# Attention's values in two halves around the second scores, and TensorE's weighted sums in two halves by their reads

## The chip, the cores and the metric

The kernel runs on one core of a Trainium2 chip. The metric is device microseconds of one execution; the time of a kernel is the median of its runs.

## The reference

Four blocks work on 1024 tokens (4 images of 16 x 16) of 192 channels, in float32, each with a norm in front and its input added behind. Block A is a mixture of 8 experts of which each token takes two, with a shared gated layer beside it. B is a mixture of which each token takes one expert. C is attention with 12 heads over the 256 positions of an image. D is again a mixture with two experts for each token.

```
# C, attention
attn  = q * scale @ k^T + rel_h + rel_w         # 48 (image, head) pairs, 256 x 256 each
probs = softmax(attn, axis=-1)
x     = x + (probs @ v) @ proj_w + proj_b
# A and D, the sum over two experts of each token
x     = x + weight[0] * y[expert 0] + weight[1] * y[expert 1]
```

## The kernel before

All instructions are written out by hand for each engine, with semaphores between the engines; each engine takes its own in the order in which they stand in the program.

**Attention.** The loop has 12 steps of four heads each (`STEPS`, `HEADS_A_STEP`); three steps make an image. In step k TensorE computes for the four heads of step k + 1 the scores that only serve to find the maxima (`scores`, two calls of two heads, line 1092), and for the heads of step k the transposed scores with the maximum taken off (`scores_across`, line 1115), in turn: scores, transposed scores, scores, transposed scores. Behind them it does `values(k - 1)` (line 1128): the product of the exponentials of step k - 1 with `v_pad`, two key blocks of 128 by four heads, into one PSUM bank (`o_bank`), in 8 matmuls (each float32 matmul stands as two instructions in the trace). In steps 4, 7 and 10 the projection of an image stands ahead of the values (`project`, line 1137), and a wait for its sum behind them. Last come the transposes of the maxima of step k + 1 (`maxima_across`, line 1102).

ScalarE does the exponentials (line 757). VectorE does, in step k, in this order: `turn_sums(k - 2)` (line 1497), the first maximum of step k + 1 (line 1487), `over_sums(k - 2)`, the second maximum, `widen(k - 2)` (line 1505) and `normalise(k - 2)` (line 1512), the third and fourth maximum, in steps 6 and 9 a `norm_group` of stage D (line 1226), in steps 4, 7 and 10 the `add` behind the projection (line 1517), and `less_max(k + 1)` (line 1493), which waits for the transposes. `normalise` reads the values' bank, so `values(s)` waits by `c_norm` for `normalise(s - 1)` before it writes that bank again.

**The weighted sums.** Behind the experts of A and D, SP reads the results back from `y_rows` (`load_results`, line 415): for each of four groups of two tiles one read into `gather1` and one into `gather2`, eight reads on one queue, both of a group raising the same semaphore `back[g]`. TensorE sums them with diagonal matrices of the weights (`mix`, line 999), four matmuls a group, after one wait for both reads; VectorE adds the sum to `x` (`combine`, line 1410). In D the first group is summed by VectorE alone (lines 1417 and 1421).

Of the kernel before, what the change touches and what calls it, by code (L numbers as in the profile page):

```python
# [25 lines left out]
HEADS, HD = 12, 16  # L26
PAIRS = HEADS // 2
GROUP = 2
GROUPS = NT // GROUP
HW = SIDE * SIDE  # L30
HALF = TOKENS // 2
QT = HW // P
# [12 lines left out]
HEADS_A_STEP = 4  # L45
STEPS = BATCH * HEADS // HEADS_A_STEP
# [3 lines left out]
def build(nc, a, out):  # L50
# [5 lines left out]
    with ExitStack() as ctx:  # L56
        def sb(name, shape, dt=f32):
            return ctx.enter_context(nc.sbuf_tensor(name, shape, dt))[(slice(None),) * len(shape)]

        def sem(name):  # L60
            return ctx.enter_context(nc.semaphore(name))
# [3 lines left out]
        y_rows = nc.dram_tensor("y_rows", [1 + 2 * TOKENS + TILES_A * P, C], f32, kind="Internal").ap()  # L65
# [7 lines left out]
        gather1 = xn  # L73
        gather2 = sb("gather2", [P, NT, C])
# [130 lines left out]
        v_pad = carve(arena, P, QT, HEADS, 32)  # L205
        probst = [carve(arena, P, QT, HW) for _ in range(HEADS)]
# [58 lines left out]
        A = Stage("A", 1e-6, 2, TILES_A, FA, fc1, fc1_bias, fc2, fc2_bias, tile_w_a, tile_out_a, gate[0], P, slice(REST, P))  # L265
        B = Stage("B", 1e-5, 1, TILES_B, FB, w1, w1_bias, w2, w2_bias, tile_w_bd, tile_out_bd, gate[1], CH, slice(0, CH + 1))
        D = Stage("D", 1e-5, 2, TILES_D, FB, w1, w1_bias, w2, w2_bias, tile_w_bd, tile_out_bd, gate[2], CH, slice(0, CH + 1))
        Cn = Norm("C", 1e-6)

        def in_buffer(tiles, u):  # L270

            return (tiles - u + DEPTH - 1) // DEPTH

        def moved(s, j):

            u = j % DEPTH
            earlier = {"A": (), "B": (A,), "D": (A, B)}[s.name]
            return 16 * (sum(in_buffer(e.tiles, u) for e in earlier) + j // DEPTH + 1)

        back = [sem(f"back{g}") for g in range(GROUPS)]  # L280
        back_before = {"A": 1, "B": 3, "D": 4}

        pad_row, zeros_ready, consts, ones_row = (sem(n) for n in ("pad_row", "zeros_ready", "consts", "ones_row"))
        shared_in, shared_out_in, shared_gate_ps, shared_up_ps, shared_gelu, shared_hid, shared_y_ps, shared_added, shared_biased = (
# [32 lines left out]
        def values_at(s):  # L317

            return (s_banks[2] if s == STEPS - 1 else o_bank)[:, 0:HW]
# [17 lines left out]
        def _(sp):  # L337
# [57 lines left out]
            def by_token(rows, k, g):  # L395

                first = 1 + k * TOKENS + g * GROUP * P
                return rows[first:first + GROUP * P, :].rearrange("(t p) c -> p t c", p=P)
# [10 lines left out]
            def load_results(s):  # L409

                for u in range(DEPTH):
                    sp.wait_ge(stored[u], moved(s, DEPTH * (in_buffer(s.tiles, u) - 1) + u))
                for g in range(GROUPS):
                    for k in range(s.choices):
                        sp.dma_start((gather1, gather2)[k][:, g * GROUP:(g + 1) * GROUP, :],
                                     by_token(y_rows, k, g)).then_inc(back[g], 16)

            store_xn(A)
            load_beside_experts()
# [351 lines left out]
        def _(pe):  # L771
# [221 lines left out]

            def mix(s, g):

                pe.wait_ge(back[g], 16 * (back_before[s.name] + s.choices))
                for t in range(g * GROUP, (g + 1) * GROUP):
                    for k, rows in enumerate((gather1, gather2)):
                        last = pe.matmul(bank[2 + g][:, (t % GROUP) * C:(t % GROUP + 1) * C], diagonal[:, k * NT + t, :], rows[:, t, :],
                                         start=(t % GROUP == 0 and k == 0 and (s is D or g == 0)), stop=(k == 1 and t % GROUP == 1),  # L1000
                                         skip_group_check=True)
                last.then_inc(mixed_ps, 1)
# [80 lines left out]
            def scores(s, p):  # L1083
                if p == 0:
                    pe.wait_ge(c_aug[s % RING], 64 * (s // RING + 1))
                first = HEADS_A_STEP * s + 2 * p
                if first + 1 >= 3:
                    pe.wait_ge(c_max, first - 1)
                for n in range(QT):
                    for h in range(2):  # L1090
                        rows = slice(64 * h, 64 * h + 3 * HD)
                        last = pe.matmul(s_banks[(first + h) % 3][:, n * HW:(n + 1) * HW], q_ring[s % RING][rows, p, n * P:(n + 1) * P],  # L1092
                                         k_ring[s % RING][rows, p, :], start=True, stop=True)
                        if n == QT - 1:
                            last.then_inc(c_s_ps, 1)
# [9 lines left out]
            def scores_across(s, p):  # L1105
                pe.wait_ge(c_less, s + 1)
                first = HEADS_A_STEP * s + 2 * p
                if first == 2:
                    pe.wait_ge(c_v, 4)
                if first + 1 >= 3:  # L1110
                    pe.wait_ge(c_exp, first - 1)
                for k in range(QT):
                    for h in range(2):
                        rows = slice(64 * h, 64 * h + 3 * HD + 1)
                        last = pe.matmul(t_banks[(first + h) % 3][:, k * HW:(k + 1) * HW], k_ring[s % RING][rows, p, k * P:(k + 1) * P],  # L1115
                                         q_less[s % 2][rows, p, :], start=True, stop=True)
                        if k == QT - 1:
                            last.then_inc(c_t_ps, 1)

            def values(s):  # L1120

                pe.wait_ge(c_exp, HEADS_A_STEP * (s + 1))
                pe.wait_ge(c_v_pad, s // 3 + 1)
                if 1 <= s < STEPS - 1:
                    pe.wait_ge(c_norm, s)
                for k in range(QT):
                    for j in range(4):
                        last = pe.matmul(values_at(s)[32 * j:32 * j + 32, :],  # L1128
                                         v_pad[:, k, 4 * (s % 3) + j, :], probst[(4 * s + j) % HEADS][:, k, :],
                                         start=(k == 0), stop=(k == QT - 1), skip_group_check=True)  # L1130
                last.then_inc(c_o_ps, 1)

            def project(b):
                pe.wait_ge(c_norm, 3 * b + 3)
# [11 lines left out]
            value_block(3)  # L1146
            maxima_across(0)
            for k in range(STEPS):
                for p in range(2):
                    if k + 1 < STEPS:  # L1150
                        scores(k + 1, p)
                    scores_across(k, p)
                if k >= 4 and k % 3 == 1:
                    project(k // 3 - 1)
                if k >= 1:
                    values(k - 1)
                if k >= 4 and k % 3 == 1:
                    pe.wait_ge(c_added, k // 3)
                if k + 1 < STEPS:
                    maxima_across(k + 1)  # L1160

            values(STEPS - 1)
            pe.wait_ge(D.gate_in, 32)
            turn(D, 0)
            turn(D, 1)
# [31 lines left out]
        def _(dve):  # L1197
            steps = [0]

            def link(ins):  # L1200
                steps[0] += 1
                ins.then_inc(dve_step, 1)
                dve.wait_ge(dve_step, steps[0])
# [198 lines left out]
            def combine(s, g):  # L1402
                ts = range(g * GROUP, (g + 1) * GROUP)
                by_tensor = s.choices == 2 and g in BY_TENSOR[s.name]
                if not by_tensor:
                    dve.wait_ge(back[g], 16 * (back_before[s.name] + s.choices))
                if by_tensor:
                    group = slice(ts[0], ts[-1] + 1)
                    dve.wait_ge(mixed_ps, mixed(s, g))
                    dve.tensor_tensor(x[:, group, :], x[:, group, :], bank[2 + g][:, 0:GROUP * C].rearrange("p (n c) -> p n c", n=GROUP),  # L1410
                                      ALU.add).then_inc(s.combined, 1)
                elif s.choices == 1:
                    group = slice(ts[0], ts[-1] + 1)
                    dve.tensor_tensor(x[:, group, :], x[:, group, :], gather1[:, group, :], ALU.add).then_inc(s.combined, 1)
                else:
                    for t in ts:
                        last = dve.scalar_tensor_tensor(x[:, t, :], gather1[:, t, :], weight[0][:, t:t + 1], x[:, t, :],
                                                        ALU.mult, ALU.add)
                    link(last)
                    for t in ts:  # L1420
                        last = dve.scalar_tensor_tensor(x[:, t, :], gather2[:, t, :], weight[1][:, t:t + 1], x[:, t, :],
                                                        ALU.mult, ALU.add)
                    last.then_inc(s.combined, 1)
                dve.wait_ge(s.combined, g + 1)
# [198 lines left out]
```

## Time and profile before

| | us |
|---|---|
| median of 3 runs | 476.86 |
| lowest, highest | 476.61, 479.43 |
| the profiled execution | 478.49 |
| its span | 476.8 |
| TensorE busy in it | 455.9 |
| VectorE busy | 293.3 |
| ScalarE busy | 235.8 |

The profiled execution is one of its own, with its own time; the span runs from its first instruction to its last. The mean granted clock of TensorE over it was 0.985 of full speed (2.4 GHz).

### The profile page before, as it was taken

To read this page: it belongs to the slowest core of one execution; us is meant where nothing else is said; L and a number is where in the kernel's file an instruction comes from. 1 tells how busy PE (TensorE), PEld (TensorE's weight loads), DVE (VectorE), ACT (ScalarE), POOL (GpSimd) and SP (SyncE) were. 2 spreads that over 40 slices of the span, in tenths; PEclk is the share of its full clock that TensorE was granted. 3 is DMA by queue.
4 is the path that set the end of the run, shared out by engine and by line. 5 is a ranking of instruction groups with operands and counts; after the bars stand their busy time and mean duration, and the time that the engine had idled before them with its cause. 6 is when DMAs were issued, how large, how long until landed. Compare 5 with 4: busy or idle time off the path is not lost.

```text
span 476.8 us, 18835 instructions
## 1 busy us (share of the span) xinstructions
PE 455.9 (96%) x7554; PEld 381.3 (80%) x7554; DVE 293.3 (62%) x882; ACT 235.8 (49%) x718; POOL 147.0 (31%) x187
## 2 busy tenths in 40 slices
PE   6999999999998999999998999998989999999997
PEld 6535888888988999999577667765888999999996
DVE  5285677775567565636334786895576556565643
ACT  1313777667021878773440433242203977777730
POOL 4523355563224144322700000110004335353320
PEclk9999999999999999999999999998978999999999
DMA  7993365764571111113254599931201011111106
GB/s 238 302 289 111 97 186 173 210 179 119 180 260 38 29 37 47 36 34 106 67 165 122 186 273 260 254 103 34 67 0 45 28 47 45 44 47 45 36 29 198
DMA packets 50688, 56.86 MB, mean 119 GB/s; under 512 B 6439, under 2 KB 43945, under 8 KB 50602
## 3 DMA queue, kind: packets, MB, share of 16 engines
q1 hardware_dynamic: 44378, 44.54, 32.7%
q0 software_dynamic: 4992, 10.23, 7.8%
q8 instruction: 61, 1.00, 0.8%
q10 hardware_dynamic: 1232, 0.89, 0.6%
q14 instruction: 25, 0.20, 0.1%
HBM read 42.66 MB, written 12.98 MB: 117 GB/s over the span
## 4 chain that ended last, share of the span: by engine, by line
PE 83%; DVE 10%; DMA 3%; issue 2%; ACT 1%; DVEq 1%; POOL 1%; SPq 0%; POOLq 0%
PE bank L895 17%; PE bank L871 13%; PE bank L880 8%; PE bank L790 7%; PE bank L1092 5%; PE bank L1115 4%; PE bank L780 4%; PE bank L1128 3%; PE bank L940 3%; PE bank L982 2%; PE bank L783 2%; PE bank L1137 2%; PE bank L1022 2%; PE bank L1043 2%; PE bank L1102 1%
## 5 line engine op out<-in xcount | busy, mean ns | idle before, releaser
L671 ACT ACTIVATE hidt<-bank,tile_bias 128x64 f32<-128x64 f32 x544 | 117.5, 346 | 51.2 <-PE bank L880 50.9
L562 POOL DMA_INDIRECT y_rows<-gather,back_row_of x52 | 59.0, 1134 | 123.1 <-DVE gather L1374 120.0
L897 PE MATMUL bank<-arena,hidt 128*64 128x192 f32 x384 | 67.5, 327 | 0.0
L895 PE MATMUL bank<-w,hidt 128*64 x384 | 67.5, 327 | 0.0
L790 PE MATMUL bank<-ident 128*128 128x128 f32 x466 | 63.2, 297 | 3.9 <-POOL token_at L523 3.9
L871 PEld LDWEIGHTS bank<-xt,arena 128*64 128x64 f32 x1856 | 60.5, 138 | 4.7 <-DVE xt L1353 2.4
L790 PEld LDWEIGHTS bank<-ident 128*128 128x128 f32 x466 | 60.0, 210 | 4.5 <-POOL token_at L523 3.9
L871 PE MATMUL bank<-xt,arena 128*64 128x64 f32 x1856 | 61.7, 222 | 1.7 <-DVE xt L1353 1.1
L552 POOL DMA_INDIRECT gather<-x_rows,row_of x52 | 51.6, 993 | 32.6 <-issue 18.4
L1342 DVE COPY arena<-w 128x768 f32 (+1 forms) x128 | 51.3, 463 | 13.6 <-issue 10.7
L895 PEld LDWEIGHTS bank<-w,hidt 128*64 128x64 f32 x384 | 51.5, 137 | 6.3 <-issue 0.3
L757 ACT ACTIVATE arena<-bank 128x512 f32<-128x512 f32 x48 | 26.0, 594 | 56.1 <-PE bank L1115 56.1
L1374 DVE TENSOR_TENSOR gather<-bank,w_bias 64x192 f32<-64x192 f32 x64 | 22.7, 355 | 49.5 <-PE bank L897 48.9
L897 PEld LDWEIGHTS bank<-arena,hidt 128*64 128x64 f32 x384 | 51.5, 137 | 0.0
L683 ACT ACTIVATE arena<-w 128x1152 f32 x32 | 37.9, 1185 | 10.2 <-DVE expert_of L1313 9.2
L880 PE MATMUL bank<-xt,arena 64*64 64x64 f32 x1856 | 36.9, 222 | 0.0
L1487 DVE TENSOR_REDUCE arena<-bank 128x2 f32<-128x512 f32 x48 | 31.3, 678 | 6.4 <-PE bank L1092 6.3
L880 PEld LDWEIGHTS bank<-xt,arena 64*64 64x64 f32 x1856 | 31.1, 134 | 3.1 <-issue 0.3
L897 PE MATMUL bank<-xn,hidt 128*64 128x192 f32 x160 | 29.3, 327 | 0.0
L895 PE MATMUL bank<-arena,hidt 128*64 x160 | 29.2, 327 | 0.0
L1092 PE MATMUL bank<-arena 48*128 48x256 f32 x192 | 27.2, 402 | 1.7 <-DVE arena L1487 1.2
L1115 PE MATMUL bank<-arena 49*128 49x256 f32 x192 | 25.6, 384 | 1.6 <-DVE arena L1493 0.8
(190 smaller groups left out, 766.1 us busy)
## 6 DMA issues: line engine op xcount, KB each, us to landing
w<-in_w_b SPq DMA_DIRECT2D x8, 576.0 KB
w<-in_w_d SPq DMA_DIRECT2D x8, 576.0 KB, 7.8
x_rows<-xn SPq DMA_DIRECT2D x20, 192.0 KB, 2.5
arena<-in_fc SPq DMA_DIRECT2D x8, 384.0 KB, 6.9
w<-in_w_b SPq DMA_DIRECT2D x8, 384.0 KB
w<-in_w_d SPq DMA_DIRECT2D x8, 384.0 KB, 5.3
xn<-y_rows SPq DMA_DIRECT2D x12, 192.0 KB, 3.3
q_rows<-w SPq DMA_DIRECT2D x3, 768.0 KB, 4.3
```

The lines of the kernel that those rows point to most:

```text
L552: pool.indirect_dma_start(out=xs[u], out_offset=None, in_=x_rows, in_offset=bass.IndirectOffsetOnAxis(row_of[:, j:j + 1], 0)).then_inc(til ...
L562: pool.indirect_dma_start(out=y_rows, out_offset=bass.IndirectOffsetOnAxis(back_row_of[:, j:j + 1], 0), in_=y[u], in_offset=None).then_inc ...
L671: last = act.activation(hidt[u][:, n * per + k, own], h_ps[u][n][:, k * P + half * SEG:k * P + (half + 1) * SEG], ACT.Gelu, bias=tile_bias ...
L683: act.activation(s.tile_out[j % 2], s.w_out[:, ds(e, 1), :, :].rearrange("p o k c -> p (o k) c"), ACT.Copy).then_inc(tile_out_in, 1)
L790: pe.matmul(scratch[:, 0:P], ident[:, :], ident[:, :], start=True, stop=True)
L871: pe.matmul(h_ps[u][n][g * SEG:(g + 1) * SEG, k * P + half * SEG:k * P + (half + 1) * SEG], s.tile_w[u][half][0][:, f:f + SEG], xt[u][:, 0 ...
L880: last = pe.matmul(h_ps[u][n][g * SEG:(g + 1) * SEG, k * P + half * SEG:k * P + (half + 1) * SEG], s.tile_w[u][half][1][rows, f:f + SEG], ...
L895: pe.matmul(y_banks[u][0:SEG, 0:C], hidt[u][:, k, 0:SEG], s.w_out[:, ds(e, 1), k, :], start=(k == 0), stop=(k == s.chunks - 1))
L897: last = pe.matmul(y_banks[u][SEG:P, 0:C], hidt[u][:, k, SEG:P], s.tile_out[u][:, k, :], start=(k == 0), stop=(k == s.chunks - 1))
L1092: last = pe.matmul(s_banks[(first + h) % 3][:, n * HW:(n + 1) * HW], q_ring[s % RING][rows, p, n * P:(n + 1) * P], k_ring[s % RING][rows, ...
L1115: last = pe.matmul(t_banks[(first + h) % 3][:, k * HW:(k + 1) * HW], k_ring[s % RING][rows, p, k * P:(k + 1) * P], q_less[s % 2][rows, p, ...
L1342: dve.tensor_copy(s.tile_w[u][half][c], s.w_in[c][:, ds(e, 1), :].rearrange("p o f -> p (o f)"))
```

## The change

`values(s)` becomes `values(s, k)`, one call for each key block of 128. All waits stand in the first call, and `c_o_ps` is raised in the second. In the loop the first call moves ahead of the second `scores`; the second stays where the whole stood. `mix` waits for the two reads of a group apart, each with a semaphore of its own, and does both tiles of `gather1` and then both of `gather2`. `combine`, where VectorE sums by itself, waits for the second read behind its work on the first. SP's reads raise the two semaphores; their order is as before. VectorE's order in the attention loop is as before.

```diff
+        second_back = [sem(f"second_back{g}") for g in range(GROUPS)]
+        back_at = {"A": 2, "B": 3, "D": 4}
+        second_back_at = {"A": 1, "D": 2}
...
-                                     by_token(y_rows, k, g)).then_inc(back[g], 16)
+                                     by_token(y_rows, k, g)).then_inc((back, second_back)[k][g], 16)
...
             def mix(s, g):
-                pe.wait_ge(back[g], 16 * (back_before[s.name] + s.choices))
-                for t in range(g * GROUP, (g + 1) * GROUP):
-                    for k, rows in enumerate((gather1, gather2)):
+                for k, rows in enumerate((gather1, gather2)):
+                    if k == 0:
+                        pe.wait_ge(back[g], 16 * back_at[s.name])
+                    else:
+                        pe.wait_ge(second_back[g], 16 * second_back_at[s.name])
+                    for t in range(g * GROUP, (g + 1) * GROUP):
...
-            def values(s):
-
-                pe.wait_ge(c_exp, HEADS_A_STEP * (s + 1))
-                pe.wait_ge(c_v_pad, s // 3 + 1)
-                if 1 <= s < STEPS - 1:
-                    pe.wait_ge(c_norm, s)
-                for k in range(QT):
-                    for j in range(4):
...
+            def values(s, k):
+
+                if k == 0:
+                    pe.wait_ge(c_exp, HEADS_A_STEP * (s + 1))
+                    pe.wait_ge(c_v_pad, s // 3 + 1)
+                    if 1 <= s < STEPS - 1:
+                        pe.wait_ge(c_norm, s)
+                for j in range(4):
...
+                if k == QT - 1:
+                    last.then_inc(c_o_ps, 1)
...
             for k in range(STEPS):
-                for p in range(2):
-                    if k + 1 < STEPS:
-                        scores(k + 1, p)
-                    scores_across(k, p)
+                if k + 1 < STEPS:
+                    scores(k + 1, 0)
+                scores_across(k, 0)
+                if k >= 1:
+                    values(k - 1, 0)
+                if k + 1 < STEPS:
+                    scores(k + 1, 1)
+                scores_across(k, 1)
                 if k >= 4 and k % 3 == 1:
                     project(k // 3 - 1)
                 if k >= 1:
-                    values(k - 1)
+                    values(k - 1, 1)
...
                 if not by_tensor:
-                    dve.wait_ge(back[g], 16 * (back_before[s.name] + s.choices))
+                    dve.wait_ge(back[g], 16 * back_at[s.name])
...
                     link(last)
+                    dve.wait_ge(second_back[g], 16 * second_back_at[s.name])
```

## Rows read from the trace of the kernel before

**Rows 1.** The page: the chain that ended last, by engine.
```profile
PE 83%; DVE 10%; DMA 3%; issue 2%; ACT 1%; DVEq 1%; POOL 1%; SPq 0%; POOLq 0%
```

**Rows 2.** Timeline, step 3: start, duration, engine, line, operation, count, idle before.
```profile
276.71 1.14 PE L1092 MATMUL bank<-arena 48*128 48x256 f32 x8
276.82 0.69 DVE L1493 TENSOR_TENSOR arena<-arena,bank 128x512 f32<-128x512 f32 x1 [1.01 <-PE bank L1102]
...
277.68 1.03 PE L1115 MATMUL bank<-arena 49*128 49x256 f32 x8
277.88 0.69 DVE L1487 TENSOR_REDUCE arena<-bank 128x2 f32<-128x512 f32 x1
...
278.62 0.73 PEld L1092 LDWEIGHTS bank<-arena 48*128 48x128 f32 x8 [0.32 <-DVE arena L1487]
...
279.59 1.03 PE L1115 MATMUL bank<-arena 49*128 49x256 f32 x8
279.63 0.42 DVE L1512 TENSOR_TENSOR arena<-bank,arena 128x256 f32<-128x256 f32 x1
279.97 1.28 DVE L1487 TENSOR_REDUCE arena<-bank 128x2 f32<-128x512 f32 x2
...
280.55 1.07 PE L1128 MATMUL bank<-arena 128*32 128x256 f32 x16
...
281.56 0.66 PE L1102 MATMUL bank<-ident,arena 128*128 128x128 f32 x4
...
282.14 1.14 PE L1092 MATMUL bank<-arena 48*128 48x256 f32 x8
```

**Rows 3.** Timeline, step 10, which has a projection.
```profile
319.01 1.13 PE L1092 MATMUL bank<-arena 48*128 48x256 f32 x8
...
322.85 2.22 PE L1137 MATMUL bank<-arena 128*128 128x192 f32 x12
...
325.00 1.07 PE L1128 MATMUL bank<-arena 128*32 128x256 f32 x16
325.11 0.56 DVE L1517 TENSOR_TENSOR x<-x,bank 128x384 f32<-128x384 f32 x1 [0.99 <-PE bank L1137]
326.00 0.66 PE L1102 MATMUL bank<-ident,arena 128*128 128x128 f32 x4
```

**Rows 4.** Timeline, VectorE, end of step 9 and start of step 10.
```profile
318.03 0.61 DVE L1226 BATCH_NORM_STATS2 bn<-x 128x6 f32<-128x192 f32 x2
...
319.12 0.69 DVE L1493 TENSOR_TENSOR arena<-arena,bank 128x512 f32<-128x512 f32 x1
```

**Rows 5.** Timeline, step 0: scores, their maxima, and the transposes that wait.
```profile
262.76 1.13 PE L1092 MATMUL bank<-arena 48*128 48x256 f32 x8 [0.38 <-DVE arena L1487]
...
263.93 1.29 DVE L1487 TENSOR_REDUCE arena<-bank 128x2 f32<-128x512 f32 x2 [0.62 <-PE bank L1092]
...
265.27 0.66 PE L1102 MATMUL bank<-ident,arena 128*128 128x128 f32 x4 [0.51 <-DVE arena L1487]
```

**Rows 6.** Timeline, step 11 and the last values.
```profile
328.49 0.42 DVE L1512 TENSOR_TENSOR arena<-bank,arena 128x256 f32<-128x256 f32 x1
...
329.34 1.72 PE L1115 MATMUL bank<-arena 49*128 49x256 f32 x8 [0.77 <-ACT arena L757]
...
330.99 2.98 PE L1128 MATMUL bank<-arena 128*32 128x256 f32 x32
```

**Rows 7.** Windows: length, busy (count) by engine, granted clock, DMA share, GB/s.
```profile
252.00:256.00 4.00, 2.72 (x23) 2.16 (x21) 0.68 (x2) 0.00 (x0) 0.00 (x0) 1.00 0.63 178
326.00:330.00 4.00, 2.45 (x21) 1.78 (x19) 3.06 (x10) 1.08 (x2) 0.00 (x0) 0.97 0.06 21
330.00:333.00 3.00, 3.00 (x26) 1.32 (x26) 0.01 (x1) 1.08 (x2) 0.69 (x1) 0.50 0.00 0
```

**Rows 8.** Timeline, weight loader in the sums of A and of D.
```profile
128.51 0.30 PEld L999 LDWEIGHTS bank<-xn,tile_w 128*128 128x128 f32 x2 [0.38 <-DMA gather<-y_rows]
...
470.81 0.30 PEld L999 LDWEIGHTS bank<-xn,tile_w 128*128 128x128 f32 x2 [0.26 <-DMA gather<-y_rows]
```

More of the change, by code:

```diff
@@ L280, in build @@
         back = [sem(f"back{g}") for g in range(GROUPS)]
-        back_before = {"A": 1, "B": 3, "D": 4}
+        second_back = [sem(f"second_back{g}") for g in range(GROUPS)]
+        back_at = {"A": 2, "B": 3, "D": 4}
+        second_back_at = {"A": 1, "D": 2}
         pad_row, zeros_ready, consts, ones_row = (sem(n) for n in ("pad_row", "zeros_ready", "consts", "ones_row"))
@@ L1118, in scores_across @@
                             last.then_inc(c_t_ps, 1)
-            def values(s):
-                pe.wait_ge(c_exp, HEADS_A_STEP * (s + 1))
-                pe.wait_ge(c_v_pad, s // 3 + 1)
-                if 1 <= s < STEPS - 1:
-                    pe.wait_ge(c_norm, s)
-                for k in range(QT):
-                    for j in range(4):
[L1128 to L1131, printed above, removed]
+            def values(s, k):
[5 more added lines that the diff above has]
+                for j in range(4):
+                    last = pe.matmul(values_at(s)[32 * j:32 * j + 32, :],
+                                     v_pad[:, k, 4 * (s % 3) + j, :], probst[(4 * s + j) % HEADS][:, k, :],
+                                     start=(k == 0), stop=(k == QT - 1), skip_group_check=True)
+                if k == QT - 1:
+                    last.then_inc(c_o_ps, 1)
             def project(b):
@@ L1160, in _ @@
                     maxima_across(k + 1)
-            values(STEPS - 1)
+            values(STEPS - 1, 0)
+            values(STEPS - 1, 1)
             pe.wait_ge(D.gate_in, 32)
```

## The prediction

> **What bounds the kernel now.** I read the chain of work that ended last first: TensorE holds 83% of it, VectorE 10% [rows 1]. So what counts is what TensorE does next and whom it waits for. Then I read the timeline of the two places that the change touches.
>
> The first is the attention loop. Call a step's start S0, the moment when `scores(k+1, 0)` begins. One plain step without a projection, k = 3, runs from 276.71 to 282.14, 5.43 us, and TensorE goes from one group to the next almost without a hole [rows 2]: first scores at 0, first transposed scores at 0.97, second scores at 1.91, second transposed scores at 2.88, the values of the step before at 3.84, the transposes of the maxima at 4.85, next S0 at 5.43. There is one short wait: the weight loader idles 0.32 us ahead of the second scores, until VectorE's first maximum (277.88 + 0.69 = 278.57). VectorE's own order is what matters below: `less_max` at 0.11, first maximum at 1.17, and `normalise(k - 2)` only at 2.92, ending at 3.34 (279.63 + 0.42 = 280.05); then the last two maxima, 1.28 us together. So the values, at 3.84, find their `normalise` done with just 0.5 us to spare. That small margin is the point of the whole forecast.
>
> The second place is the sums by TensorE after stages A and D. There the weight loader idles 0.38 us (A) and 0.26 us (D) for a read from `y_rows` [rows 8], once each.
>
> **Part one: values split and moved.** The number of matmuls stays the same. The first half of `values(k - 1)` now stands between the first transposed scores and the second scores, where the engine arrives at 1.91. It carries all the waits of the old `values`: the exponentials, `v_pad`, and `c_norm`, which for k from 2 to 11 asks that `normalise(k - 2)` is done. The exponentials are no trouble. `normalise(k - 2)` is: VectorE's order is untouched and it ends at 3.34. A wait ends some 0.05 us behind its releaser (the maxima end at 263.93 + 1.29 = 265.22, the transposes start at 265.27, [rows 5]), so the first half starts at 3.39, 1.48 us late. Behind this wait are queued on TensorE the second scores, the second transposed scores, the second half and the transposes; and behind the second scores VectorE's last two maxima, for which the transposes wait.
>
> What follows in a plain step, from S0:
> - The first half of the values lasts 0.50 us if it is half of the 1.01 us between 280.55 and 281.56 [rows 2], and 1.01 at most, if halving saved nothing. Part of the 1.01 is the start of a group, which each half pays, so I take 0.57, near the lower end, as the larger part of the 1.01 is the stream of the matmuls themselves (the next instruction's row starts while they run). Second scores then start at 3.96.
> - VectorE's maximum starts 1.17 us behind its scores (262.76 to 263.93, [rows 5]): 5.13. Two maxima take 1.28: 6.41. The transposes start at 6.46. On TensorE the second transposed scores are at 4.93 and the second half at 5.89, ending at 6.46 too: VectorE and TensorE arrive together.
> - The transposes take 0.58 to the next S0 (281.56 to 282.14): 7.04 instead of 5.43, so +1.61 us.
>
> The matmuls of `values` write tiles 32 columns wide (128*32 in their row), those of the scores around them 128 wide [rows 2]. The Trainium skill (TensorEngine Tiling, Key Properties) says that changing the tiling mode drains the engine; by that, the two changes of mode that each step gains are a cost of this edit, and a half costs more than 0.50. No row here shows a drain by itself. By 0.50 the sum would be 0.6 us less over nine steps.
>
> Steps k = 2, 3, 5, 6, 8, 9 are plain: 6 x 1.61 = 9.7 us.
>
> Steps k = 4, 7, 10 have a projection behind the second transposed scores. Now they last 7.57 (S0 319.01, transposes 326.00, that is 6.99, and 0.58, [rows 3]). Changed: projection at 5.89, second half 2.15 later (322.85 to 325.00) at 8.04, VectorE's `add` 2.26 behind the projection's start (325.11) at 8.15, ending at 8.71, transposes at 8.76, next S0 at 9.34: +1.77, three times, 5.3 us.
>
> In steps 6 and 9 VectorE also does a `norm_group` between the last maximum and `less_max`, 1.09 us (318.03 to 319.12, [rows 4]). Now it is hidden: `less_max` starts at 0.11 all the same. With the last maximum at 6.41 it ends at 7.50, where `less_max` is wanted at 7.15: 0.35 late, and everything in the next step hangs on it. Twice: 0.7 us.
>
> Step 1 has no wait on `c_norm` (there is nothing to normalise), so it costs only the second group start, some 0.1 us. Step 0 is unchanged.
>
> Step 11 has no further scores. There `normalise(9)` ends at 328.91 (328.49 + 0.42) and TensorE idles until 329.34, where the second transposed scores wait for the exponentials [rows 6]. The first half fits into that hole. It takes 0.5 us from the work at 330.99, but the exponentials of the last two heads still end the wait there, and the granted clock is 0.50 in that stretch [rows 7]. I take 0; it could give back as much as 1.3 us, if the 1.72 us of the second transposed scores became the 1.03 of full clock and the half taken out, 0.5, stayed out. Loss there is bounded by a half of values, 0.6.
>
> Nothing else in part one costs: ScalarE's exponentials wait for scores that come later, not earlier, and the ring loads on SP, which wait for transposed scores of three steps before, get more time, as do stage D's weights queued behind them.
>
> **Part two: the sums split by their reads.** The four matmuls of a group are the same, in another order; each read has its own semaphore; SP issues the same reads in the same order. The gain is bounded by the idle time that a second read causes: 0.38 in A, 0.26 in D, together 0.64 us. In D the matmul itself follows the group before almost directly. In A the sums feed VectorE's `combine` and norms, whose second group was not waiting. So I take 0.1 us. VectorE's own group in D starts on its first read earlier, but its store is not the last one. A loss: four more waits, already satisfied or at worst at the time of the old one, so 0.
>
> **The sum.** 9.7 + 5.3 + 0.7 + 0.1 - 0.1 = 15.7 us. The profiled execution took 478.49, so 494.2 on that base. The median of the three runs is 476.86, 1.63 less; the difference between executions is not part of the change, so I carry the 15.7 over to the median: 492.5 us. With the bounds (0.6 less for the half, 1.3 less at the end, 0.5 less in the sums; 4.0 more if the half costs 1.01, 0.6 more in step 11) the forecast's own range is 490 to 497.
>
> **The rivals.**
> - *The clock falls in the loop* (chance 0.27). The loop now runs at clock 1.00. Speaking for it: between 326 and 330 TensorE was busy 2.45 of 4 us and the stretch behind it, 330 to 333, shows 0.50 [rows 7]. In the changed step, the 4 us from 1.0 on hold 1.48 idle, so 2.5 busy, the same share. Against: 252 to 256, busy 2.72 of 4, kept 1.00. At 0.50 the first half and the second scores, which lie on the path, take 1.5 us more. In half of nine steps this is 7 us: 499.5; in all, 506; if the clock stays low longer, 508.
> - *VectorE's chain gets shorter* (0.06). From `less_max` to `normalise` VectorE works without a hole while TensorE writes the banks beside it; with TensorE stopped behind its wait, each operation might take less. Every 0.1 us taken off 3.34 is 0.1 us off each of the nine steps; 0.5 us, a seventh of the chain, would be 4.5: 488. Against: the first maximum took 0.69 in this step and half of a pair of 1.29 where it ran alone [rows 2, 5], which is hardly less.
> - *The wait isn't there* (0.03). If `normalise(k - 2)` were done by the time that TensorE reaches the first half, at 1.91, the half would fill the wait of 0.32 us in ten steps, 3.2 us, and with the 0.64 of the sums and 0.77 of step 11 the time would be 476.86 - 4.6 = 472. It decides at 1.96 us behind S0: `normalise` must end before. Against: it ends at 3.34, behind two maxima that need scores of the same step, and VectorE's order does not change.
>
> **How the numbers follow.** Forecast 0.64, clock 0.27, shorter chain 0.06, no wait 0.03. A measurement here can tell about 1%, 4.8 us, from no change. The first three all lie more than that above 476.86, so slower has 0.97; of the last, 0.02 within 1% and 0.01 faster. The range, 488 to 503, holds the forecast, half of the clock case and most of the shorter chain.
>
> **What would show it.** In the changed trace: TensorE waits ahead of the values' first half for VectorE's `normalise`, some 1.4 us in each of ten steps; a plain step of 7.0 us, a projection step of 9.3; VectorE idles ahead of the third maximum, and the transposes wait for the fourth. The sums after A and D start within 0.3 us of where they would. It is wrong if that wait is under 1 us, if steps are not some 1.6 us longer, or if the granted clock leaves 1.00 between the second and the tenth step.

## The result and the profile after

| | before | after |
|---|---|---|
| median, us (5 runs each) | 477.27 | 492.31 |
| lowest, highest | 476.61, 479.43 | 489.56, 492.92 |
| the profiled execution | 478.49 | 489.56 |
| its span, us | 476.8 | 487.8 |

The ratio of the times is 1.0299, with a 95% interval of 1.0252 to 1.0345: the kernel became 15 us slower. The two profiled executions are only 11.1 us apart, since that of after is the fastest of its five, 2.8 us below their median, and that of before lies 1.2 us above its own; where the other 4 us went is shown below. In the experiments a few executions fell into a slower state: the ratios leave them out, the medians are of all.

In the lines, PE is TensorE's matmuls, PEld its weight loads, DVE VectorE, ACT ScalarE and POOL GpSimd.

The page of after, chain by engine, answers to [rows 1]: TensorE's share has fallen from 83% to 76%, VectorE's has risen from 10% to 16%.

```profile
PE 76%; DVE 16%; issue 3%; DMA 2%; ACT 1%; DVEq 1%; POOL 1%; SPq 0%; POOLq 0%
```

The list of TensorE's waits in after (waiting line, releasing line, us in total, times, longest) has a line at its top that before doesn't have: the values (L1133 in this kernel) wait for `normalise` (L1524), ten times. By the timeline nine of these waits, 1.37 to 1.49 us each, lie in steps 2 to 10, and one of 0.49 in step 11.

```profile
PE bank L1133 <- DVE arena L1524: 13.6, 10, 1.5
PE bank L792 <- POOL token_at L525: 3.9, 1, 3.9
```

The timeline of step 3 of after answers to [rows 2]. Scores are L1097, transposed scores L1120, values L1133, transposes of the maxima L1107; on VectorE `less_max` is L1505, the maxima L1499, `normalise` L1524.

```profile
278.74 1.13 PE L1097 MATMUL bank<-arena 48*128 48x256 f32 x8
278.85 0.69 DVE L1505 TENSOR_TENSOR arena<-arena,bank 128x512 f32<-128x512 f32 x1 [0.75 <-PE bank L1107]
...
279.71 1.03 PE L1120 MATMUL bank<-arena 49*128 49x256 f32 x8
...
281.65 0.43 DVE L1524 TENSOR_TENSOR arena<-bank,arena 128x256 f32<-128x256 f32 x1
...
282.22 0.64 PE L1133 MATMUL bank<-arena 128*32 128x256 f32 x8 [1.48 <-DVE arena L1524]
282.79 1.14 PE L1097 MATMUL bank<-arena 48*128 48x256 f32 x8
...
283.76 1.03 PE L1120 MATMUL bank<-arena 49*128 49x256 f32 x8
283.96 1.29 DVE L1499 TENSOR_REDUCE arena<-bank 128x2 f32<-128x512 f32 x2 [1.88 <-PE bank L1097]
284.72 0.16 PEld L1133 LDWEIGHTS bank<-arena 128*32 128x32 f32 x8 [0.33 <-issue]
...
285.30 0.66 PE L1107 MATMUL bank<-ident,arena 128*128 128x128 f32 x4
...
285.89 1.13 PE L1097 MATMUL bank<-arena 48*128 48x256 f32 x8
```

Behind the step's start, 278.74, these are: transposed scores at 0.97, `normalise` ending at 3.34 (281.65 + 0.43), first half at 3.48, second scores at 4.05, maxima at 5.22, transposes at 6.56, next step at 7.15. `normalise` ends where it did before; TensorE stands 1.48 us for it, and VectorE then stands 1.88 us for the scores that were queued behind it. Every plain step reads the same.

Step 10, with a projection (L1143) and its `add` (L1529), answers to [rows 3], and the `less_max` in it, late behind the `norm_group` of step 9, to [rows 4].

```profile
333.38 1.14 PE L1097 MATMUL bank<-arena 48*128 48x256 f32 x8
333.65 0.68 DVE L1505 TENSOR_TENSOR arena<-arena,bank 128x512 f32<-128x512 f32 x1
...
336.89 0.64 PE L1133 MATMUL bank<-arena 128*32 128x256 f32 x8 [1.37 <-DVE arena L1524]
...
339.39 2.22 PE L1143 MATMUL bank<-arena 128*128 128x192 f32 x12
341.54 0.64 PE L1133 MATMUL bank<-arena 128*32 128x256 f32 x8
341.64 0.56 DVE L1529 TENSOR_TENSOR x<-x,bank 128x384 f32<-128x384 f32 x1 [1.16 <-PE bank L1143]
342.25 0.66 PE L1107 MATMUL bank<-ident,arena 128*128 128x128 f32 x4
```

From the start to the transposes it is 8.87 us, 6.99 before: 1.88 more. `less_max` comes at 0.27 instead of 0.11, and the first half at 3.51 instead of 3.48: the late `less_max` costs next to nothing.

Windows of after (length, busy and count by engine, granted clock, DMA share, GB/s) answer to [rows 7]: a stretch of the loop with the wait in it, the last step, and the front of stage D.

```profile
304.00:308.00 4.00, 2.52 (x28) 1.59 (x26) 2.08 (x6) 1.08 (x2) 0.00 (x0) 1.00 0.75 193
343.00:350.00 7.00, 5.05 (x52) 2.53 (x52) 4.13 (x15) 2.52 (x6) 0.69 (x1) 1.00 0.00 0
351.00:364.00 13.00, 11.68 (x104) 10.77 (x104) 6.92 (x28) 2.31 (x7) 0.69 (x1) 1.00 0.20 62
```

TensorE's clock stayed at 1.00 (2.4 GHz) in this execution as long as TensorE worked. Before, the same front of stage D, 15 us from the last projection on, had a mean of 0.77:

```profile
336.00:351.00 15.00, 14.30 (x101) 13.61 (x101) 6.74 (x29) 2.02 (x7) 0.69 (x1) 0.77 0.18 54
```

Landmarks of the two profiled executions (starts, us; each is a row of the timelines) show where the two differ:

| | before | after | after less before |
|---|---|---|---|
| transposes of the maxima, step 0 | 259.85 | 259.99 | 0.14 |
| the same, step 11 | 326.00 | 342.25 | 16.25 |
| turn of the last values | 334.05 | 349.33 | 15.28 |
| last projection | 336.08 | 351.36 | 15.28 |
| VectorE's first instruction behind D's ranks | 350.05 | 363.19 | 13.14 |
| end | 476.8 | 487.8 | 11.0 |

The loop costs 16.1 us. Step 11 gives back 1.0; its timeline in after answers to [rows 6]:

```profile
343.69 1.13 PE L1120 MATMUL bank<-arena 49*128 49x256 f32 x8 [0.78 <-DVE arena L1505]
345.32 0.64 PE L1133 MATMUL bank<-arena 128*32 128x256 f32 x8 [0.49 <-DVE arena L1524]
345.89 1.13 PE L1120 MATMUL bank<-arena 49*128 49x256 f32 x8
346.95 0.64 PE L1133 MATMUL bank<-arena 128*32 128x256 f32 x8
348.19 1.07 PE L1133 MATMUL bank<-arena 128*32 128x256 f32 x16 [0.60 <-ACT arena L759]
```

Behind the last projection, where the change touches only the sums, 4.3 more come back. Two of them lie ahead of VectorE's first instruction behind D's ranks, which waited 2.35 us for TensorE before and 0.52 after; the other two behind it, 0.3 of them in the sums of D and most of the rest right behind the ranks, where the clock of before was still 0.70 on average from 355.05 to 360.05 (1.00 in after):

```profile
350.05 0.29 DVE L1262 TENSOR_TENSOR over<-bank,seg_at 128x128 f32<-128x128 f32 x1 [2.35 <-PE bank L831]
```

```profile
363.19 0.29 DVE L1273 TENSOR_TENSOR over<-bank,seg_at 128x128 f32<-128x128 f32 x1 [0.52 <-PE bank L833]
```

Warm-up matmuls, whose result nobody reads, stand in front of the ranks. Before, at a clock of 0.50, the 12 of them took 5.26 us (344.07 to 349.33), and the ranks, whose input was done at 347.56 (347.34 + 0.22), came 1.8 us late. After, at 1.00, the 12 took 2.92 us and were done ahead of the ranks' input. The clock differs between executions of one kernel: the profiled one of after had 1.000 on average and took 489.6, the other four had 0.992 or 0.993 and took 490.8 to 492.9. Where in those four it fell is not known, as only one execution has a trace.

### The profile page after: what moved, and what is told of

Its sections match the earlier page's. It is cut to its first block, busy times and chain, and to the rows that moved or that the text cites. A ratio compares the mean times of both kernels' runs of the same rounds, so it can differ in the third digit from the quotient of the medians.

```text
span 487.8 us, 18836 instructions
## 1 busy us (share of the span) xinstructions
PE 452.7 (93%) x7554; PEld 375.3 (77%) x7554; DVE 293.3 (60%) x882; ACT 235.8 (48%) x718; POOL 147.4 (30%) x187
## 4 chain that ended last, share of the span: by engine, by line
PE 76%; DVE 16%; issue 3%; DMA 2%; ACT 1%; DVEq 1%; POOL 1%; SPq 0%; POOLq 0%
PE bank L897 17%; PE bank L873 13%; PE bank L882 8%; PE bank L792 6%; PE bank L1097 5%; PE bank L782 3%; DVE arena L1499 3%; PE bank L942 3%; PE bank L1133 2%; PE bank L984 2%; PE bank L785 2%; PE bank L1120 2%; PE bank L1143 2%; PE bank L1027 2%; PE bank L1048 1%
## 5 line engine op out<-in xcount | busy, mean ns | idle before, releaser
L792 PE MATMUL bank<-ident 128*128 128x128 f32 x466 | 58.9, 284 | 3.9 <-POOL token_at L525 3.9
L1353 DVE COPY arena<-w 128x768 f32 (+1 forms) x128 | 51.3, 463 | 13.6 <-issue 10.7
L792 PEld LDWEIGHTS bank<-ident 128*128 128x128 f32 x466 | 55.7, 198 | 4.6 <-POOL token_at L525 3.9
L1499 DVE TENSOR_REDUCE arena<-bank 128x2 f32<-128x512 f32 x48 | 31.3, 678 | 23.8 <-PE bank L1097 23.7
L685 ACT ACTIVATE arena<-w 128x1152 f32 x32 | 37.9, 1184 | 10.1 <-DVE expert_of L1324 9.2
L622 POOL COPY arena<-gather 128x384 f32<-128x384 f32 x4 | 2.0, 507 | 93.0 <-PE bank L1133 68.0
L1097 PE MATMUL bank<-arena 48*128 48x256 f32 x192 | 27.2, 402 | 1.7 <-DVE arena L1499 1.2
```

Of the source, the lines that this page charges most:

```text
L685: act.activation(s.tile_out[j % 2], s.w_out[:, ds(e, 1), :, :].rearrange("p o k c -> p (o k) c"), ACT.Copy).then_inc(tile_out_in, 1)
L792: pe.matmul(scratch[:, 0:P], ident[:, :], ident[:, :], start=True, stop=True)
L1353: dve.tensor_copy(s.tile_w[u][half][c], s.w_in[c][:, ds(e, 1), :].rearrange("p o f -> p (o f)"))
L1499: dve.tensor_reduce(neg_max[s % 2][:, i // 2, :, 64 * (i % 2) + 3 * HD], s_banks[h % 3].rearrange("p (n k) -> p n k", n=QT), AX.X, ALU.max ...
```

## The experiments

"Changed" is the changed kernel, "before" the kernel before; each ratio is to runs of before on the same chip. Loop lengths are from the transposes of step 0 to those of step 11: 66.15 before, 82.26 changed.

**Attention part alone, and sums alone.** The attention run undoes the split of the sums; the other makes that split in the kernel before.

```diff
# attention alone, against changed
-                for k, rows in enumerate((gather1, gather2)):
-                    if k == 0:
-                        pe.wait_ge(back[g], 16 * back_at[s.name])
-                    else:
-                        pe.wait_ge(second_back[g], 16 * second_back_at[s.name])
-                    for t in range(g * GROUP, (g + 1) * GROUP):
+                pe.wait_ge(back[g], 16 * (back_before[s.name] + s.choices))
+                for t in range(g * GROUP, (g + 1) * GROUP):
+                    for k, rows in enumerate((gather1, gather2)):
```

> The attention part alone; the sums and their reads as before. Theory: all of the loss is here, a plain step is 7.15 us and the time 492, as with both parts (the sums give 0.5 us at most). Rival (the sums' split costs or gains some us of its own): more than 3 us away from 492.

Measured: 492.42 us, ratio 1.0342 (1.0272 to 1.0411); plain steps of 7.15 us, loop 82.29, the same ten waits, 13.6 us. All of the loss is here, within what can be measured.

> The sums' split alone; attention as before. Theory: 477, the same within what can be measured; in the trace the matmuls of the sums in D take 3.9 us from first to last against 4.4 before, so 0.4 us less, and those of A end at most 0.3 us earlier. Rival (the split reads matter): 3 us or more faster.

Measured: 475.45 us, ratio 0.9994 (0.9964 to 1.0024), the same. In D the sums on TensorE take 4.09 us from the first start to the last end (466.36 to 469.64 + 0.81), before 4.37 (469.31 to 473.19 + 0.49): the wait of [rows 8] is gone, and 0.3 us with it, where 0.4 was expected. In A the wait is gone too: from the same first start (126.94, before 126.96) the sums end 0.4 us earlier (132.30, before 132.68), expected at most 0.3. The timeline of this run's sums in D, where each line is two tiles of one read:

```profile
466.36 0.82 PE L1004 MATMUL bank<-xn,tile_w 128*128 128x192 f32 x4
467.01 0.81 PE L1004 MATMUL bank<-gather,tile_w 128*128 128x192 f32 x4
467.66 0.81 PE L1004 MATMUL bank<-xn,tile_w 128*128 128x192 f32 x4
...
469.64 0.81 PE L1004 MATMUL bank<-gather,tile_w 128*128 128x192 f32 x4
```

**The wait's reason taken away.** The values bank is copied by ScalarE, VectorE reads the copy, and the next values wait for the copy alone.

```diff
+            def copy_values(s):
+                act.wait_ge(c_o_ps, s + 1)
+                if s >= 2:
+                    act.wait_ge(c_norm, s - 1)
+                act.activation(o_copy[s % 2], values_at(s), ACT.Copy).then_inc(c_copied, 1)
...
             for k in range(STEPS):
+                if k >= 2:
+                    copy_values(k - 2)
                 exps(k)
+            copy_values(STEPS - 2)
...
-                        pe.wait_ge(c_norm, s)
+                        pe.wait_ge(c_copied, s)
...
-                dve.transpose(sums_turned[s % 2], values_at(s)).then_inc(c_turned, 1)
+                dve.transpose(sums_turned[s % 2], values_from(s)).then_inc(c_turned, 1)
```

> The changed kernel, with the reason of the wait taken away: ScalarE copies each finished values bank to SBUF, VectorE's turn_sums and normalise read the copy, and the values wait for that copy instead of normalise. Theory (the wait for normalise is the whole cost): the first half starts at 1.9 us behind the step's start without a stop, a plain step falls from 7.15 to about 5.55 us (5.43 before, and the start of one more group), and the time is 478, within 1% of the kernel before. Rival (the splitting itself costs, by the changes between 32 and 128 columns or by colder matmuls): steps stay near 7 us and the time above 488.

Measured: 478.56 us, ratio 1.0047 (1.0003 to 1.0092). The values are gone from the list of TensorE's waits; plain steps are 5.60 us, the loop 68.54. One step on TensorE (values L1148, scores L1112, transposed scores L1135):

```profile
283.43 1.13 PE L1112 MATMUL bank<-arena 48*128 48x256 f32 x8
284.39 1.03 PE L1135 MATMUL bank<-arena 49*128 49x256 f32 x8
285.35 0.64 PE L1148 MATMUL bank<-arena 128*32 128x256 f32 x8
285.92 1.13 PE L1112 MATMUL bank<-arena 48*128 48x256 f32 x8
```

The first half starts 1.92 us behind the step's start, where the prediction saw TensorE arrive, and takes 0.57. So 13.7 of the loop's 16.1 us went with the wait, and 2.4 are the price of the split itself: 0.17 in a plain step, and 0.31 to 0.45 in a projection step (7.88, 8.03 and 8.03 against 7.57, 7.58 and 7.58). There the whole half stands ahead of the projection and its `add`, and the transposes come right behind the `add` (done at 309.89, transposes at 309.94).

**The copy alone, in the kernel before (control).** The same edit, with the values whole and in their old place.

```diff
-                    pe.wait_ge(c_norm, s)
+                    pe.wait_ge(c_copied, s)
```

> The kernel before, with ScalarE's copy of the values alone (control for the copied run). Theory: the values had 0.5 us to spare and the copy is off TensorE's path; a plain step stays at 5.43 us and the time at 476, the same; so the copied changed kernel's steps of 5.60 are longer by the second group start and nothing else. Rival (the copy itself makes steps shorter or longer, and hid a part of the split's cost): 3 us or more away from 476.

Measured: 476.17 us, ratio 0.9982 (0.9951 to 1.0014); plain steps 5.43 us, loop 66.16. The copy changes nothing in the loop, so the 0.17 us by which the copied changed kernel's plain steps are longer come from the split. Behind the loop the last projection comes 11.1 us after the last transposes (325.72 to 336.84), 10.1 before; the clock was 0.50 from 330 to 335 in this execution, and before only until 333. Whether the copy or the execution made that difference is not shown.

**Normalise earlier.** VectorE's order alone is altered.

```diff
-                if k + 1 < STEPS:
-                    maxima(k + 1, 0)
                 if k >= 2:
                     over_sums(k - 2)
-                if k + 1 < STEPS:
-                    maxima(k + 1, 1)
-                if k >= 2:
                     widen(k - 2)
                     normalise(k - 2)
                 if k + 1 < STEPS:
+                    maxima(k + 1, 0)
+                    maxima(k + 1, 1)
                     maxima(k + 1, 2)
```

> The changed kernel, with VectorE's order altered alone: in each step turn_sums, over_sums, widen and normalise come ahead of all four maxima, so normalise ends at about 2.33 us behind the step's start and not 3.34. Theory (dose: the step is as long as normalise is late): the first half starts at 2.5, a plain step lasts 6.15 us, 1.0 less than 7.15, and the time is 483. Rival (the wait for normalise is only a place where another delay shows): steps stay at 7.1 us, because the maxima, now later, hold the scores instead; 492 or more.

Measured: 484.92 us, ratio 1.0162 (1.0088 to 1.0237); plain steps 6.14 us, loop 73.49. The waits in total:

```profile
PE bank L1133 <- DVE arena L1524: 4.8, 10, 0.5
```

**First half behind the second scores.**

```diff
                 scores_across(k, 0)
-                if k >= 1:
-                    values(k - 1, 0)
                 if k + 1 < STEPS:
                     scores(k + 1, 1)
+                if k >= 1:
+                    values(k - 1, 0)
                 scores_across(k, 1)
```

> The changed kernel, with the first half one place further back: behind the second scores instead of ahead of them. Theory (the step is as long as TensorE stands at the half): TensorE comes there at 2.9 us and stops until 3.5, so 0.6 instead of 1.5; the second scores are no longer behind it, so VectorE's last maxima don't move; a plain step lasts 6.2 us and the time is 483 to 484. Rival (any half of the values inside the scores costs what it did in front of them): 490 or more.

Measured: 482.54 us, ratio 1.0149 (1.0083 to 1.0216); plain steps 6.27 us, loop 74.52, waits as follows:

```profile
PE bank L1133 <- DVE arena L1524: 4.4, 10, 0.5
```

In all three kernels the last of the ten waits, 0.49, is that of step 11, behind the end of what is measured as the loop; the other nine lie in it. So the changed kernel and the three runs give one series, in the loop: 13.11 us of waiting with 16.11 of loss, 4.34 with 7.34 (normalise earlier), 3.94 with 8.37 (behind the second scores), none with 2.39 (copied). Loss less wait is 3.00, 3.00, 4.43 and 2.39. Only the place behind the second scores is dearer, by 1.4 us; one part of it, 0.1 in a step, is seen in the second transposed scores, which take 1.07 us to the next group there (286.97 to 288.04) and 0.96 elsewhere.

**The front of stage D.** The sums' split, and fewer warm-up matmuls.

```diff
-            keep_warm(12, bank[2])
+            keep_warm(4, bank[2])
             ranks(D)
```

> The sums' split alone, and ahead of stage D's ranks 4 instead of 12 warm-up matmuls. Tests where 4 us of the profiled pair went behind the loop: in the profile before, the granted clock was 0.50 there and the 12 took 5.3 us, so the ranks came 1.9 us late. Theory (warm-up matmuls at the lower clock hold the ranks): no more than 0.6 us of idle VectorE ahead of the first instruction behind the ranks, whatever the clock, and a time 0 to 2 us below the sums alone. Rival (the missing warm-up matmuls let the clock fall later, in the table or the experts): the same or 1 to 3 us slower.

Measured: 475.52 us, ratio 0.9991 (0.9962 to 1.0019). The wait is the expected 0.6, yet the time is the same. The clock was 1.00 while the four ran; behind them TensorE stood 2.41 us for the ranks' input, and from 348 to 352 the clock was 0.50, which makes a mean of 0.79 in the window below.

```profile
348.48 0.29 DVE L1267 TENSOR_TENSOR over<-bank,seg_at 128x128 f32<-128x128 f32 x1 [0.61 <-PE bank L833]
```

```profile
343.00:350.00 7.00, 4.34 (x41) 4.08 (x41) 4.39 (x20) 0.79 (x3) 0.00 (x0) 0.79 0.17 52
```

The sums alone, with 12 matmuls and a clock between the two levels, waited 1.24 us here, so 0.6 us is what this run can have saved against them, and 1.7 against the profiled kernel before:

```profile
348.73 0.29 DVE L1267 TENSOR_TENSOR over<-bank,seg_at 128x128 f32<-128x128 f32 x1 [1.24 <-PE bank L833]
```

The rival is not excluded: the wait got shorter, the time did not, and where the rest went is not shown beyond this one trace.

**The last step alone.** The sums' split, the loop as before, but for step 11:

```diff
                     scores_across(k, p)
+                    if k == STEPS - 1 and p == 0:
+                        values(k - 1, 0)
...
                 if k >= 1:
-                    values(k - 1)
+                    if k < STEPS - 1:
+                        values(k - 1, 0)
+                    values(k - 1, 1)
```

> The sums' split, and the values' first half moved in the last step of the loop alone, where there are no further scores and TensorE idles for the exponentials. Theory: no wait arises in the loop, a plain step stays 5.43 us, the first half fills the hole of 0.8 us, and the turn of the last values comes some 0.5 to 0.9 us earlier behind the last transposes of maxima (8.05 us before); time 475, which can't be told from before by time alone. Rival (normalise comes too late there too): the turn comes at 8.05 us or later.

Measured: 477.17 us, ratio 1.0004 (0.9973 to 1.0035). Steps 5.43. The last values are turned 7.07 us behind the last transposes (324.60 to 331.67), 8.05 before: the 1.0 us is there in the profile, and not to be seen in the times, which spread from 472.0 to 478.7 and one at 482.1. The expected reason, that the half fills the hole, is not what the rows show. The half waits 0.49 us for `normalise` and lets the second transposed scores start 3.63 us behind the transposes, where the sums alone start them at 3.34. What differs the other way is the clock 4 to 6 us behind the transposes: 0.50 in the sums alone (first window), 1.00 here (second).

```profile
330.00:332.00 2.00, 2.00 (x18) 0.68 (x18) 0.00 (x0) 1.09 (x2) 0.69 (x1) 0.50 0.00 0
```

```profile
328.60:330.60 2.00, 1.40 (x20) 0.56 (x20) 0.45 (x1) 1.09 (x2) 0.69 (x1) 1.00 0.00 0
```

**The harmless parts together** (the two edits above in one kernel).

> The three parts that lost nothing, together: the sums' split, the first half moved in the last step alone, and 4 instead of 12 warm-up matmuls ahead of stage D's ranks. Theory (1.0 us from the last step, up to 1.9 us from the ranks, 0.4 us from the sums, each only in the executions in which its wait stands): 474 to 476, 0 to 3 us below the kernel before. Rival (where the clock falls decides, and the parts only move it): no difference, 476 to 478.

Measured: 475.30 us, ratio 0.9992 (0.9961 to 1.0024): no difference. Here the clock was 0.50 from 343 to 349, all around the four warm-up matmuls, and VectorE's wait for the ranks is 0.61 us again, so with four of them the ranks are not held at either clock. Step 11 ran at 1.00. No kernel of this study beats the kernel before by what could be measured.

## Why the prediction came out, point by point

- **The mechanism.** The half of the values took the wait for `normalise` to a place where `normalise` is not done in steps 2 to 10: TensorE comes at 1.92, it ends at 3.34. Nine waits of 1.37 to 1.49 us are in the trace, and taking their reason away brings 478.56. This is shown, by removal and by dose. The sign that I named, 1.4 us in each of ten steps, was one too many for my own sum, which counts nine: in step 11 the wait is 0.49.
- **The plain step, +1.61, measured +1.72.** The half's 0.57 is right, as are the 1.17 to the maxima and, within 0.01, the 0.58 to the next step. The step "a wait ends 0.05 us behind its releaser" is too small here: from the end of `normalise` (281.65 + 0.43 = 282.08) to the half at 282.22 it is 0.14.
- **The projection step, +1.77, measured +1.88 on average of three** (9.43, 9.47 and 9.46 against 7.57, 7.58 and 7.58): the same 0.1.
- **The `norm_group`, 0.7 in two steps, measured under 0.1.** A mis-sized term. `less_max` followed 0.92 us and not 1.09 behind the last maximum's end, so it came 0.17 late and not 0.35, and the first maximum doesn't hang on `less_max` alone: it waits for its scores until 1.17 in any case, so most of the delay fell into slack. "Everything in the next step hangs on it" failed.
- **Step 11, 0, measured -1.0.** "The first half fits into that hole" failed: it waits for `normalise` and puts the second transposed scores 0.3 us later (3.64 behind the transposes, 3.34 before). The gain came by the clock, which I had taken as given at 0.50: at 1.00 these scores take 1.13 us and not 1.72. That was the condition of my bound of 1.3 (its two terms, 0.69 and 0.5, make 1.2). The clock here goes with the kernel, in the eleven profiles: it falls to 0.50 for some 3 us or more in the four kernels that do not split the values (before, sums alone, before copied, less warm-up), and stays at 1.00 all through step 11 in the seven that have a half there. Two pairs differ by the half in this step alone (sums alone and last step only; less warm-up and both). With one profile for each, that the half keeps the clock up is likely; why it does stays open.
- **The loop's sum.** Predicted 15.8, measured 16.1: the errors of 1.0 up (plain and projection steps) and 0.6 down (`norm_group`) partly cancel.
- **The sums.** -0.1 predicted, -0.3 measured in D and -0.4 in A by profile; no time can tell it. In after those of A start 0.44 us later than before (127.40, 126.96), more than the 0.3 that I named. That is hardly the split, as kernels without it start them at 126.53 (before copied) and 127.08 (attention alone).
- **The second start.** With no wait left, a plain step is 0.17 us longer (5.60 against 5.43), in which the changes of mode and whatever else a second group start costs are not told apart. The Trainium skill (TensorEngine Tiling (Array Packing), Key Properties) says that a change of the tiling mode drains TensorE. The trace agrees in sign, but shows no drain by itself.
- **The clock rival** did not come: in the profile of after the clock is 1.00 through the loop, though TensorE was busy 2.52 of 4 us in a stretch of it, about what before had in front of its fall [rows 7]. It is 1.00 in the loop of all eleven profiles; for the other executions no trace tells it.
- **The base.** 492.5 on the median, measured 492.31. The close hit is partly luck: the profiled pair differs by 11.1, as step 11 gave 1.0 and the part behind the last projection 4.3, of which 3.8 lie where the clock differs (0.77 and 1.00 in D's front), and none of this is a term of the sum. Among the eleven profiles the clock fell to 0.50 there in six (before, sums alone, behind scores, before copied, less warm-up, both) and some us behind it in a seventh (values copied). Why in these and not in the others stays open.

## What to carry to other kernels

Before work is moved ahead in an engine's order, look up when each of its waits was satisfied in the old place, as a time from the start of the loop's step: a wait with 0.5 us to spare, moved 1.9 us ahead, becomes a stop of 1.5 us in every step, and what stands behind it is held too. If the wait is for a buffer that another engine still reads, free the buffer first (here a copy by an engine with time to spare took 13.7 us of loss away, which brought the kernel back to the time before and not below it), or move the reader ahead as well. A split that fills no hole still pays for its second start, here 2.4 us in the loop.

## What the runs showed of the hardware

Executions of one kernel differ in TensorE's mean clock, and in time with it: 19 of the kernel before on one chip had 0.982 to 1.000 and took 473.8 to 480.5 us. The two profiled executions had a mean of 0.77 and of 1.00 over the same front of stage D, and 4.3 us between them behind the last projection, about a fourth of the effect that was studied; 0.3 of it are the sums.

Where the clock falls can go with a small change of order: in step 11 it fell in the four profiles without a half of the values and in none of the seven with one, in one profile of each.

Warm-up matmuls that run at the lower clock can hold what they stand in front of: 12 of them took 5.26 us at 0.50 and held the ranks for 1.8, and 2.92 us at 1.00 and held them for none. With four of them the ranks were held at neither clock, without a gain in the time.
